# Second and third edge walk: VectorE adds the older tile first, then writes the next tile's one-hot, then the wide one-hot for the routing

## What was changed

In the order of VectorE's stages, `add` moves ahead of `set_hot` in conv2 and msg; `set_tile_hot` (the list `routing`) stays last. conv1 (`ranks`), cos and gat keep their order. Nothing else changes.

```diff
                     routing = [(set_tile_hot, 0)] if routes else []
                     ranking = [(set_rank_hot, 0), (read_place, 3)] if ranks else []
-                    staged_turns(dve, {"conv": [(set_hot, 0), (add, 3)] + ranking + routing, "msg": [(set_hot, 0), (add, 3)] + routing,
+                    staged_turns(dve, {"conv": ([(set_hot, 0), (add, 3)] if ranks else [(add, 3), (set_hot, 0)]) + ranking + routing,
+                                       "msg": [(add, 3), (set_hot, 0)] + routing,
                                        "cos": [(set_hot, 0), (score, 5), (weigh_hot, 7), (add, 9)],
```

## What the kernel has to compute

```python
def _graph_conv(h, s, d, W, b, norm_src, norm_dst):
    h = h * norm_src
    m = jax.ops.segment_sum(h[s], d, num_segments=N)
    m = m * norm_dst
    return m @ W + b
...
h = _graph_conv(x, s, d, W1, b1, norm_src, norm_dst)      # first walk, "conv1"
...
h = _graph_conv(h, s, d, W2, b2, norm_src, norm_dst)      # second walk, "conv2"
...
msgs = edge_weight[:, None] * h[edge_src]                 # third walk, "msg"
agg = jax.ops.segment_sum(msgs, edge_dst, num_segments=N_NODES)
```

## Where the time went without the edit

| | before |
| --- | --- |
| median of three runs | 13518.02 us (13514.6 to 13518.74) |
| the profiled execution's own time, its span | 13543.97 us, 13541.9 us |
| PE, DVE, POOL busy, whole span | 9953.9 (74%), 8841.1 (65%), 8756.9 (65%) us |
| DVE `add` (L1395), all five walks, x8800 | 2777.2 us busy, mean 316 ns |
| DVE `tile_hot` (L1328), x1100 recorded under this name | 762.9 us busy, mean 694 ns |
| POOL gathers of conv1 and conv2 (L1184), x3520 | 3524.2 us busy, mean 1001 ns |
| POOL gathers of msg (L1184), x1760 | 1817.6 us busy, mean 1033 ns; idle before them 673.4 us, of it 532.0 "issue" |

### One profiled run, no edit

One profiled execution on the slowest core, in us unless ns is written; L12 is line 12 of the kernel. 1 busy time (PEld: TensorE's weight loads), 2 busy tenths in 40 slices (PEclk: granted clock), 3 DMA queues, 4 the chain that ended last, 5 costly groups with the idle time before them and its releaser, 6 DMA issues. The chain is left out here.

```text
span 13541.9 us, 289043 instructions
## 1 busy us (share of the span) xinstructions
PE 9953.9 (74%) x54305; PEld 6360.8 (47%) x54306; DVE 8841.1 (65%) x34040; ACT 4344.9 (32%) x15653; POOL 8756.9 (65%) x8833
## 2 busy tenths in 40 slices
PE   4645555558888888688888864777777578888887
PEld 4423333343333333444444433555555356666666
DVE  5556656666666666666666666777777667777777
ACT  0000000024444444333333322333333156666653
POOL 0067777757777777377777752777777267777750
PEclk5555555559999999799999986988998578888889
DMA  0133333322222222122222211222222334444430
GB/s 22 43 91 80 80 80 80 80 80 75 74 74 74 74 74 74 40 51 51 51 51 51 50 42 33 54 54 54 54 54 54 40 98 107 107 107 107 107 79 19
DMA packets 622432, 903.90 MB, mean 67 GB/s; under 512 B 309406, under 2 KB 448958, under 8 KB 622133
## 3 DMA queue, kind: packets, MB, share of 16 engines
q0 software_dynamic: 367040, 816.32, 24.2%
q1 hardware_dynamic: 255348, 87.11, 2.5%
HBM read 845.50 MB, written 59.83 MB: 67 GB/s over the span
## 5 line engine op out<-in xcount | busy, mean ns | idle before, releaser
L1395 DVE TENSOR_TENSOR sums<-sums,bank 128x128 f32 (+3 forms) x8800 | 2777.2, 316 | 3129.5 <-PE bank L1275 2897.2
L1184 POOL DMA_INDIRECT conv_got<-rows_conv,conv_record x3520 | 3524.2, 1001 | 1285.7 <-issue 976.3
L1275 PE MATMUL bank<-conv_got,conv_hot 128*128 128x128 bf16 (+1 forms) x10560 | 1451.5, 261 | 1106.7 <-issue 551.6
L1184 POOL DMA_INDIRECT msg_got<-rows_msg,msg_record x1760 | 1817.6, 1033 | 673.4 <-issue 532.0
L1184 POOL DMA_INDIRECT cos_got<-rows_cos,cos_record x1760 | 1671.4, 950 | 820.7 <-issue 499.7
L1184 POOL DMA_INDIRECT gat_got<-rows_gat,gat_record x1760 | 1681.2, 955 | 543.1 <-issue 419.6
L1275 PEld LDWEIGHTS bank<-conv_got,conv_hot 128*128 128x128 bf16 x10560 | 765.0, 110 | 1956.1 <-issue 882.6
L1275 PE MATMUL bank<-gat_got,gat_hot 128*128 128x260 f32 x3520 | 1358.8, 473 | 35.8 <-DVE gat_got L1384 5.8
L1248 PE MATMUL bank<-sums,cos_hotT 128*128 x3520 | 946.0, 355 | 397.5 <-ACT cos_hotT L1436 291.9
L1275 PE MATMUL bank<-msg_got,msg_hot 128*128 128x128 f32 x3520 | 850.7, 324 | 388.4 <-DMA msg_got<-rows_msg,msg_record 321.9
L1458 ACT ACTIVATE gat_got<-gat_got 128x64 f32<-128x64 f32 x3520 | 1024.7, 341 | 0.0
(11 more groups left out here) (351 smaller groups left out, 20479.9 us busy)
## 6 DMA issues: line engine op xcount, KB each, us to landing
conv_got<-rows_conv,conv_record POOLq DMA_INDIRECT x3520
msg_got<-rows_msg,msg_record POOLq DMA_INDIRECT x1760
cos_got<-rows_cos,cos_record POOLq DMA_INDIRECT x1760
gat_got<-rows_gat,gat_record POOLq DMA_INDIRECT x1760
rows_gat<-gat_rows_rows SPq DMA_DIRECT2D x98, 130.0 KB, 2.0
rows_conv<-first_part SPq DMA_DIRECT2D x14, 672.0 KB, 4.4
conv_record<-records_dst SPq DMA_DIRECT2D x440, 16.0 KB
rows_cos<-cos_rows_rows SPq DMA_DIRECT2D x98, 65.0 KB, 1.9
```

Of the source, the lines that this page charges most:

```text
L1184: pool.indirect_dma_start(out=got[:, s, 0:width], out_offset=None, in_=rows, in_offset=bass.IndirectOffsetOnAxis(ap=record[s // HU][:, s % ...
L1275: ins = pe.matmul(bank[banks[s % len(banks)]][:, 0:right.shape[-1]], left, right, start=i == 0, stop=i == split - 1, skip_group_check=spli ...
L1395: dve.tensor_tensor(row, row, bank[banks[s % len(banks)]][:, 0:row.shape[-1]].unsqueeze(1), ALU.add).then_inc(added.handle, 1)
```

## On the chip

New time over old: 0.9892, so faster.

The kernel after takes 13371.01 us, the median of four runs (13367.77 to 13375.19), beside 13516.66 us for the kernel before, a median of four as well: 145.65 us less, a ratio of 0.9892 with a 95% interval of 0.9875 to 0.9910. The profiled execution took 13374.05 us with a span of 13371.9 us.

The account below looks back on a forecast made before the run. The prediction took GpSimd's gathers to bound conv2 and msg, with about 350 us of excess over 0.94 us each. Half of it back gave 13518 - 170 = 13350 us, range 13190 to 13600.

Parts of the forecast that it names:

- GpSimd bounds both walks: In conv2 and msg GpSimd sets the pace: 1029 conv2 gathers took 1086.7 us, idle 313.6 us; TensorE and VectorE wait.
- The wide one-hot makes the gathers long, not the transfers: In both walks, a gather starting inside the wide one-hot takes 1.32 us, against 0.94 when it meets nothing.
- What counts is what follows the add, not that the add is first: In VectorE's order, what follows the add changes from wide then narrow one-hot to narrow then wide, with no work added.
- A narrow one-hot does not hold a gather up much: A gather begun 0.21 us into a narrow one-hot of 0.25 to 0.34 us took 0.94 us, so was not stopped.
- A later one-hot hurts little: With a lag of three tiles, a tile's product still comes some 3 us after its later wide one-hot.
- The wide one-hot starts 0.2 us later, near 0.9 us after the product: In both walks, this later start wins back half of about 350 us of gather excess: 170 us.
- A gather that has begun passes: A gather begun before the wide one-hot passes it, at a cost of under 0.1 us in place of 0.37.

## Afterwards

### Why the prediction was right, and where a term was off

The prediction said 13350 us, in a range of 13190 to 13600; measured were 13371.01 us, 145.65 less than the 13516.66 before. The main cause is the one it named: in the second and third walk (conv2 and msg) GpSimd's gathers set the pace, a gather that starts more than 0.1 us into the wide one-hot (VectorE's 128x1760 write for the routing) stands until that one-hot is over, and the new order puts the wide one-hot later, in msg behind the start of nearly every gather. In msg the mean gather fell from 1033 to 964 ns, which over 1760 gathers is 121 us, nearly all of the 122 by which that walk got shorter.

- *GpSimd bounds both walks.* Right. In a stretch of conv2 after the change its gathers are busy for 1083.2 of 1400 us, and 316.0 of the 318.4 us idle are "issue", in which it waits for nothing that the profile shows; the idle time of msg did not move (673.4 and 673.2 us).
- *The wide one-hot makes the gathers long, not the transfers.* Right. With the wide one-hot cut to 64 of its 1760 columns, in the order of before, the gathers took 947 ns in conv2 and 951 in msg, and conv2's tile 1.25 us in place of 1.36. In conv2 before, a gather that began 0.1 to 0.5 us into the wide one-hot ended 0.82 us after that one-hot, nine in ten of them within 0.006 us of each other, which says the same. The Trainium skill, "SBUF — State Buffer", § Who interferes with whom, states that some VectorE instructions, `tensor_scalar` among them in its two-port modes, and GpSimd share a port pair as an exclusive lock, so that whoever comes second stands still. The trace agrees in that these gathers end at a fixed time after the one-hot. It differs where the section has whoever issues first hold the pair for the whole instruction: a wide one-hot that started up to 0.2 us after a gather ran through in its usual 0.67 to 0.68 us, and one that started 0.3 to 0.5 us after it stopped the gather.
- *What counts is what follows the add, not that the add is first.* Right. With the add first but the wide one-hot ahead of the narrow one, the kernel took 13504.11 us, 0.9994 of before (0.9984 to 1.0003); with the add last, and the narrow one-hot ahead of the wide one, 13381.34 us.
- *A narrow one-hot does not hold a gather up much.* Right: in msg after the change, where most gathers begin inside a narrow one, 4 of 790 took over 1.05 us, and all of them together took only 13.3 us in 1000 beyond 0.945 us each.
- *A later one-hot hurts little.* Right as far as the time shows: GpSimd's idle time did not grow in msg, and TensorE's before the products there fell from 388.4 to 266.3 us.
- *The wide one-hot starts 0.2 us later, near 0.9 us after the product, and half of the 350 us of excess (what the gathers of the two walks take beyond 0.94 us each) comes back.* This is the mis-sized term. The sum was near (154 us by the mean gathers), but by luck: msg gave back more than three quarters, conv2 about a sixth or less. In msg the wide one-hot moved by 0.23 us, from 0.86 to 1.09 us after the start of the product, TensorE's multiplication of a tile; gathers begin at 1.03 us there (median), and 121 of about 155 us (1760 x 0.088) came back. In conv2 it moved by 0.14 us, from 0.71 to 0.85, since the narrow bf16 one-hot lets the next instruction start 0.16 us after its own start, where msg's f32 one takes 0.26. Gathers begin there 0.88 to 1.15 us after the product (the middle half), so many still began 0.1 to 0.5 us into it: 185 of 747, where 225 of 734 had. About 33 of 195 us (1760 x 0.019 of 1760 x 0.111) came back by the two profiles, and even that is not sure: with the add first but the wide one-hot right behind it, at 0.71 us as before, conv2's gathers took 1046 ns in an execution of 13502.78 us, where the profiled execution of the kernel before (1056 ns) took 13543.97.
- *A gather that has begun passes.* Half right, and the second term that was off. A gather that began up to 0.2 us ahead of the wide one-hot passes, but one that began 0.3 to 0.5 us ahead is stopped close to its end; it ends 0.12 us after the one-hot. Gathers begun 0.2 to 0.5 us ahead lost 1.1 us of 1000 in conv2 before, and 10.0 after. It costs less than a stop near the start, which took 49.8 us of 1000 in conv2 after.

That conv2's small gain is a matter of position was tested by delaying the wide one-hot there by one needless narrow write, added to the kernel after. With the write ahead of the wide one-hot (start 1.02 us after the product) the kernel took 13337.43 us (median), 97 gathers in 1000 us began 0.1 to 0.5 us into it, and conv2's gathers took 1009 ns in the profiled execution, the fastest of the four; with the same write behind it (start 0.85) it took 13383.45 us, 189 began there, and they took 1047 ns. So added work made the kernel faster where it moved the wide one-hot, and only there. Open is why conv2 stays above msg even so: its products come at less even distances (10th to 90th percentile 1.04 to 1.67 us after the change, in msg 1.17 to 1.37), so it may be that no single start suits all of its gathers; this, and what makes them uneven, was not tested.

### What to carry to other kernels

When an engine's instruction has two typical durations, look at what another engine was doing at its start and near its end; a constant distance between the end of the one and the end of the other is the sign of a stall. Such a stall is a matter of position in the loop, so an order that costs no work can take it away, and a small shift counts: 0.17 us later was worth 46 us in conv2; find the start of both by distance from a common event (here the product) in each loop separately, since loops of the same code may differ in an operand type. Judge a reordering by what it makes neighbours, not by which stage it names first: three stages in a cycle have only two orders, whichever is named first. What is named first still sets which tile each stage works on: with the add named last, the wide one-hot came one product earlier and had to wait up to 0.3 us for its buffer in conv2.

### What the runs showed of the hardware

- A gather can be stopped at two places: shortly after its start, where it then ends 0.82 us after the wide one-hot, and close to its end, where it ends 0.12 us after it. A wide one-hot that starts between 0.1 us before the gather and 0.2 us after it fits between the two: in msg after, almost all lie there, and the mean gather is 963 ns. The Trainium skill, "SBUF — State Buffer", § A bandwidth-pool intuition that's wrong (but worth ruling out), gives an end at "DVE-end + ~115 ns" for such a blocked transfer; the second kind agrees with its 0.12 us, the first, with 0.82, still has most of the gather before it.
- It works the other way too: a wide one-hot that started 0.5 to 0.6 us after a gather took 0.80 to 0.89 us in place of 0.67 to 0.68 and ended 0.44 us after the gather did (conv2 and msg before, and conv2 with the needless write ahead of it).
- After a gather was released by the wide one-hot's end, the narrow one-hot that followed at once was not delayed by it (it took 0.25 us, its usual time, in conv2 before), nor the gather by the narrow one: it ended 0.82 us after the wide one-hot, as it does in conv2 after, where no narrow one-hot follows. What lets both go on there was not tested. At another place they do meet: a narrow one-hot that started 0.5 to 0.6 us after a gather took 0.39 us (median, conv2 before) and ended 0.02 us after that gather.
